# Two changes of order in a loop over tiles: the MLP's projection ahead of the attention scores on TensorE, small normalisation steps ahead of a convolution on VectorE

## The diff under test

Two calls move within a step, one on TensorE and one on VectorE. On TensorE the scores of tile tx are issued after the projection of tile tb and, in every fourth step, after the turning of the quantised rows. On VectorE the fourth portion of small operations is issued after the softmax sums and ahead of the two halves of the convolution. No operation is added or removed.

```diff
@@ -1311,12 +1311,12 @@
                 if tv is not None:
                     project_v(tv, 0)
                     project_v(tv, 1)
-                if tx is not None:
-                    scores(tx)
                 if tb is not None:
                     project(tb)
                 if k >= FX and (k - FX) % G4 == 0 and k - FX < NT:
                     turn_xq((k - FX) // G4)
+                if tx is not None:
+                    scores(tx)
                 if k >= FX and (k - FX) % G4 == 0 and (k - FX) // G4 < INT_GROUPS:
                     turn_steps((k - FX) // G4)
                 if tt is not None:
@@ -1698,10 +1698,10 @@
                 if tv is not None:
                     sums(tv)
                     invert(tv)
+                small(k, 3)
                 if n is not None:
                     conv_left(n)
                     conv_right(n)
-                small(k, 3)
                 if n2 is not None:
                     twice_silu(n2)
                 small(k, 4)
```

## The program it belongs to

```python
x = x + jnp.tanh(g_xattn[0]) * _L0_xattn_ref(_layernorm(x), ctx_1024, ctx_1024, ...)
x = x + jnp.tanh(g_ffn[0]) * _L0_ffn_ref(_layernorm(x), ...)
x = x + jnp.tanh(g_xattn[1]) * _L1_xattn_ref(_layernorm(x), ctx_1024, ctx_1024, mask, ...)   # 16 heads of 64
x = x + jnp.tanh(g_ffn[1]) * _L1_ffn_ref(_layernorm(x), ...)

def _L1_ffn_ref(x, w1, conv_w, conv_b, w2):
    h = bit_linear(x, w1)                                        # 128 -> 512, rows rounded to 8 bits
    h = depthwise_conv1d(h.transpose(0, 2, 1), conv_w, conv_b)   # 3 taps along the sequence
    h = jax.nn.silu(h.transpose(0, 2, 1))
    return bit_linear(h, w2)                                     # 512 -> 128
```

## Where the time went without the edit

| what | before |
|---|---|
| median of 3 runs | 1617.13 us (1614.43 to 1622.72) |
| the profiled execution | 1622.72 us, span 1621.1 us |
| TensorE matmul busy | 1482.4 us (91%) |
| VectorE busy | 1192.3 us (74%) |
| ScalarE busy | 993.1 us (61%) |
| GpSimd busy | 692.1 us (43%) |
| mean granted TensorE clock | 0.966 |

### Profiler output for the unedited kernel

One profiled execution on the slowest core, in us unless ns is written; L12 is line 12 of the kernel. 1 busy time (PEld: TensorE's weight loads), 2 busy tenths in 40 slices (PEclk: granted clock), 3 DMA queues, 4 the chain that ended last, 5 costly groups with the idle time before them and its releaser, 6 DMA issues.

```text
span 1621.1 us, 51864 instructions
## 1 busy us (share of the span) xinstructions
PE 1482.4 (91%) x20221; PEld 1225.1 (76%) x20221; DVE 1192.3 (74%) x3134; ACT 993.1 (61%) x1990; POOL 692.1 (43%) x605
## 2 busy tenths in 40 slices
PE   5999999999469999993889999999999999999988
PEld 3777777777369999993677777877888877888864
DVE  5687888898632222225788999989999899988876
ACT  3787877776134444442456666776667767677756
POOL 2334666676701111114675554454445444333310
PEclk9999999998689999996999999999999999999999
DMA  9999960010176677731110000000000000000000
GB/s 292 389 388 383 373 238 23 25 33 26 53 249 211 223 228 231 231 125 39 28 33 23 19 17 21 26 22 22 25 22 22 25 23 21 14 12 12 14 8 24
DMA packets 95626, 169.90 MB, mean 105 GB/s; under 512 B 11984, under 2 KB 43728, under 8 KB 95152
## 3 DMA queue, kind: packets, MB, share of 16 engines
q1 hardware_dynamic: 82800, 140.35, 26.2%
q0 software_dynamic: 11600, 26.10, 4.9%
q10 hardware_dynamic: 1008, 0.40, 0.1%
HBM read 75.71 MB, written 91.10 MB: 103 GB/s over the span
## 4 chain that ended last, share of the span: by engine, by line
PE 23%; DVE 21%; issue 6%; POOL 2%; ACT 2%; DMA 0%; DVEq 0%; ACTq 0%; POOLq 0%
PE L1psY L1169 4%; PE L1psY L1176 4%; PE L1psM L1218 3%; DVE L1sc L1596 3%; PE L1psY L1161 2%; PE L1psS L1187 2%; DVE L1den L1607 2%; PE L1psT L1210 2%; DVE L1x L1486 2%; DVE L1am L1658 1%; DVE L1psF L1629 1%; POOL L1yr L1758 1%; PE L1psT L1196 1%; DVE X L1489 1%; DVE L1hc L1637 1%
## 5 line engine op out<-in xcount | busy, mean ns | idle before, releaser
L926 ACT ACTIVATE GhT<-GpsH,Gwx 128x256 f32<-128x256 f32 x284 | 118.8, 471 | 155.9 <-PE GpsH L894 154.5
L1349 ACT ACTIVATE L1KT<-L1psY 128x512 f32<-128x512 f32 x128 | 77.6, 606 | 222.6 <-PE L1psY L1161 221.7
L1743 POOL TENSOR_TENSOR L1sc<-L1sc,L1top 128x1024 f32<-128x1024 f32 x64 | 121.8, 1904 | 213.5 <-DVE L1top L1603 213.5
L1748 POOL TENSOR_TENSOR L1sc<-L1sc,L1rden 128x1024 f32<-128x1024 f32 x64 | 121.9, 1905 | 175.6 <-DVE L1rden L1612 175.5
L792 POOL TENSOR_TENSOR L0sc<-L0sc,L0top 128x1024 f32<-128x1024 f32 x64 | 121.6, 1900 | 159.6 <-DVE L0top L550 159.5
L942 DVE TENSOR_TENSOR Gyg<-GpsY,Gwx 128x256 f32<-128x256 f32 x71 | 30.2, 425 | 194.5 <-PE GpsY L902 194.5
L1161 PE MATMUL L1psY<-L1cx,L1WK 128*128 128x128 f32 x1024 | 137.3, 278 | 12.2 <-DMA L1cx<-in_ctxT 12.2
L999 POOL DMA_DIRECT2D rows_out<-Gyg x71 | 38.5, 542 | 246.6 <-issue 246.6
L1169 PE MATMUL L1psY<-L1xnT,L1WQ 128*128 128x128 f32 x1024 | 142.6, 283 | 0.0
L1758 POOL DMA_INDIRECT L1yr<-rows_out,slot x128 | 123.5, 965 | 39.5 <-issue 24.7
L902 PEld LDWEIGHTS GpsY<-Gwx,GhT 128*128 128x128 f32 x1136 | 137.5, 192 | 3.4
(11 more groups left out here) (266 smaller groups left out, 3673.4 us busy)
## 6 DMA issues: line engine op xcount, KB each, us to landing
Gwx<-in_experts SPq DMA_DIRECT2D x71, 579.0 KB, 4.0
rows_in<-L0zero SPq DMA_DIRECT2D x1, 33792.0 KB, 93.5
rows_out<-L0zero SPq DMA_DIRECT2D x1, 33792.0 KB, 190.6
Gxg<-rows_in SPq DMA_DIRECT2D x71, 128.0 KB, 3.6
rows_out<-Gyg POOLq DMA_DIRECT2D x71, 128.0 KB, 3.8
L1cx<-in_ctxT SPq DMA_DIRECT2D x64, 64.0 KB, 1.9
out<-X SPq DMA_DIRECT2D x64, 64.0 KB, 1.7
L0ctxT<-in_ctxT SPq DMA_DIRECT2D x1, 2560.0 KB, 19.1
```

Source lines behind the costliest of these rows:

```text
L926: nc.scalar.activation(hT[:, u, m, :], psH[:, u, m, :], ACT.Gelu, bias=wx[:, w, ob1 + m:ob1 + m + 1]).then_inc(s["h_ready"], 1)
L1743: nc.gpsimd.tensor_tensor(sc[:, t % SR, :, :], sc[:, t % SR, :, :], broad(top[:, t % 2, :]), ALU.subtract).then_inc(s["shifted"], 1)
L1748: nc.gpsimd.tensor_tensor(sc[:, t % SR, :, :], sc[:, t % SR, :, :], broad(rden[:, t % 2, :]), ALU.mult).then_inc(s["probs_ready"], 1)
```

## Expected

The prediction took TensorE to bind, VectorE close behind. Its terms summed to 20 us without the exclusion, 55 with it in all, less what following waits absorb; it took 33 us more: 1650 us, range 1618 to 1688 us.

## Timing with the edit

Run time went up by 0.67%.

| | before | after |
|---|---|---|
| median | 1622.43 us (8 runs) | 1634.51 us (8 runs) |
| ratio | 1 | 1.0067, 95% interval 1.004 to 1.0095 |
| span of the profiled execution | 1621.1 us | 1627.7 us |
| first scores of layer 1 in it | 759.8 us | 754.1 us |
| sum of the 48 steps with a projection | 609.4 us | 621.4 us |

The kernel got slower by 0.67%, some 11 us. The two spans differ by less only because the part ahead of layer 1, which the diff doesn't touch, ended 5.7 us earlier in the execution profiled after. The sum of the 48 steps leaves that part out and is the cleaner measure, though it too is of one profiled execution each. A step is counted from the start of one hidden chunk (the matmul of L1247) to the start of the next. The sum grew by 12.0 us.

A forecast was written before the change was run, and what follows sets the result against it.

The forecast's parts named there:

- the waits on TensorE that were named: The MLP's projection waits for ScalarE (L1420) and VectorE's convolution (L1646), which 1.16 us of scores covered before.
- the light steps lose 0.4 us each: With the projection ahead of the scores, TensorE idles some 0.4 us in each of 12 to 24 light steps.
- 0.8 to 1.2 us in each of the 12 heavy steps: TensorE idles ahead of the projection until the convolution (L1646) ends, 0.8 to 1.2 us in each of 12 heavy steps.
- what following waits absorb: Deduction from the summed loss of 20 to 55 us for later waits that shrink; no separate size given.
- 1.3 us in as many steps as the exclusion strikes: A second small VectorE operation ahead of the convolution waits out GpSimd's normalise: about 1.3 us per step struck.
- The sum's upper end of 55 us: Loss over about 48 projection steps if the exclusion strikes in all the others; 20 us without it.
- The rival for a faster kernel: Residual runs under scores, small operations slip in before GpSimd, VectorE binds: 48 steps gain 0.3 us each, 1604 us; faster 0.07.

## Looking back

### Why the loss came, but at a third of the size forecast

The forecast was 33 us slower, 1650 us. Measured: 1622.43 us before, 1634.51 after, ratio 1.0067 (1.004 to 1.0095), 11 us. The direction was right and so were the waits on TensorE that were named; the size was wrong by a factor of three. That the measured time fell inside the range of 1618 to 1688 us is owed to the width of the range.

A step is counted here from one hidden chunk on TensorE (L1247) to the next. Of the 48 steps with a projection, 12 are heavy (VectorE rounds 128x512 elements in them, L1560), 12 have turned rows on TensorE, and 24 are light. The 12.0 us by which these steps grew are, term by term of the forecast: 6.1 us in the light steps (5 to 10 were forecast, 0.4 in each of 12 to 24): 0.4 us in each of 12 and 0.1 in each of the 12 that end a group of four; 2.0 us in the heavy steps (10 to 14); 6.6 us for a small operation shut out by GpSimd (up to 35); and 2.6 us of gain in the steps with turned rows, which the forecast did not have.

**The main cause of the loss.** The convolution on VectorE has to leave a PSUM bank before the MLP's projection on TensorE may write it. Before, 1.16 us of scores ran over that wait. The change puts the scores behind the projection and, on VectorE, small operations ahead of the convolution. In one step of eight (five of the 48) there are three of these, and the third one starts 0.04 us after GpSimd's 1.9 us normalise and is shut out until that ends (1.89 us for an operation of 0.17 us). TensorE then waits 1.52 us with projection and scores both behind it, and the step goes from 12.06 to 13.78 us. These five steps make 8.6 of the 12.0 us by which the 48 steps with a projection grew. With only that third operation put behind the convolution, 6.6 of the 12.0 us were gone and the ratio was 1.0038 (1.0019 to 1.0057). With all the small operations moved ahead of the sums, before GpSimd starts, the same steps fell to 12.45 us.

**The meeting of the two parts.** The forecast treated TensorE's part and VectorE's part as costs that add. With TensorE's order alone the kernel had the ratio 1.0014 (0.9998 to 1.003) and 3.1 us more in the 48 steps. With VectorE's order alone it had 0.9992 (0.9973 to 1.001) and 4.0 us less: there the scores still cover most of the wait (0.43 us left of 1.52), and in the heavy steps, 4.3 us shorter in all, operations that GpSimd had held up behind the convolution escape it (0.75 to 0.11 us, 1.00 to 0.36). Together the halves gave 12.0 us. Of the 12.9 us by which that exceeds their single effects added, 4.2 lie in the five steps above, where the cover is taken away as the wait grows. The largest part, 6.6 us, lies in the heavy steps: VectorE's gain of 4.3 us is lost there, and the trace shows its bias addition waiting 0.21 to 0.55 us for scores that now stand behind the convolution and the projection.

**Step: the light steps lose 0.4 us each.** Right in size, partly by luck. The forecast read 0.35 to 0.4 us of idle time ahead of the projection, a wait for ScalarE (L1420), from a step that has turned rows; that step showed 0.18 us of it and got 0.18 us shorter (13.25 to 13.07). The 12 light steps of 12.06 us went to 12.46 where no operation was shut out; the 12 others went from 12.31 to 12.42 only, and VectorE's order alone had made them shorter (12.12). With ScalarE's operation moved ahead of its tanh those of 12.46 us fell to 12.20, so 0.25 us is that wait; 0.15 us more lies in the new order itself. The two timelines of such a step show both. Before:

```profile
1140.43 0.38 PE L1247 MATMUL L1psF<-L1xiT,F_W1b 128*128 128x512 bf16 x1
...
1145.90 1.16 PE L1187 MATMUL L1psS<-L1KT,L1QT 64*64 64x64 f32 x64
...
1147.00 0.40 PE L1284 MATMUL L1psF<-F_W,L1qT 128*128 128x128 bf16 x4
...
1147.23 2.00 PE L1218 MATMUL L1psM<-L1WO,L1OT 128*128 128x128 f32 x16
```

After:

```profile
1139.37 0.38 PE L1247 MATMUL L1psF<-L1xiT,F_W1b 128*128 128x512 bf16 x1
...
1144.35 0.69 ACT L1420 ACTIVATE L1qT<-L1psM,L1nround 128x512 bf16<-128x512 f16 x1
1145.09 0.40 PE L1284 MATMUL L1psF<-F_W,L1qT 128*128 128x128 bf16 x4 [0.18 <-ACT L1qT L1420]
1145.42 1.16 PE L1187 MATMUL L1psS<-L1KT,L1QT 64*64 64x64 f32 x64
1146.51 2.05 PE L1218 MATMUL L1psM<-L1WO,L1OT 128*128 128x128 f32 x16
```

Counted from L1247, the first of the pair starts at 5.47 us before and 5.72 after; the output projection behind it starts at 6.80 before and 7.14 after. The scores follow the projection by 0.33 us, where the output projection had followed it by 0.23; that is 0.10 of the 0.15 us, and some 0.04 more comes in the output projection (2.05 us instead of 2.00). Why is not shown.

**Step that failed: 0.8 to 1.2 us in each of the 12 heavy steps (10 to 14 us).** The forecast saw TensorE idle ahead of the projection until the convolution is done, and added that to the step. The wait is there, 1.40 us in the step looked at, but these steps grew by 0.16 us on average, 2.0 us in all, and the one looked at from 13.81 to 13.83. Before, VectorE, which has no idle time in that step, and not TensorE set its length. TensorE had waited there in three other places for what comes from VectorE and ScalarE, 0.52, 0.62 and 0.17 us, and those waits are gone: 1.40 us stand in place of 1.31. (1.5 of the 2.0 us lie in three of the twelve: the first, and the last two, which had been 12.06 us long like a light step.) The prediction took TensorE as the engine that binds everywhere, from its 386 of 400 us of busy time, and added its idle time to a step that had room for it; what following waits absorb it named, but without a size for these steps. The list of waits of before, from 955 to 1545 us, has the idle time that TensorE already had, of which after has none in these places:

```profile
PE L1psM L1153 <- DVE X L1617: 5.7, 11, 0.6
PE L1psF L1247 <- ACT L1z L1414: 3.0, 18, 0.2
PE L1psY L1176 <- ACT L1QT L1354: 2.1, 4, 0.5
```

Two runs bear VectorE's part out: with VectorE's order alone these steps became shorter (13.12 to 12.77 us), and with the wait for ScalarE taken out of the changed kernel's light steps they became longer (13.29 to 13.55).

**Step that failed: 1.3 us in as many steps as the exclusion strikes, up to 24.** The forecast took it that a small VectorE operation put ahead of the convolution is shut out while GpSimd's 1.9 us normalise runs, so that the projection waits for the convolution longer. The mechanism was right and its size per step as well (a wait of 1.52 us where 1.6 was forecast; 1.32 us came back with the third operation alone put behind the convolution). The count was wrong: a second small operation was taken to be late, where two get in before GpSimd has the inversion's result (the inversion ends at 1129.07 us, GpSimd starts at 1129.15, and the two small operations had started at 1128.99 and 1129.01). Only the third, at 1129.19, is late, in 5 of 48 steps. The prediction's sum had 35 us between the case with and without it; that term measured 6.6 us, or 8.6 with what these steps lose as light ones. The sum's upper end of 55 us also needs 24 light steps, 12 heavy and 24 others, 60 where there are 48; with 48 it comes to 46 to 50.

**Step that was missed: a gain.** In the 12 steps with turned rows the scores now run while VectorE's residual (L1673) frees the bank for the turned steps; in the step looked at TensorE had waited 0.39 us for that and no longer does. They went from 13.28 to 13.07 us, 2.6 us in all; with TensorE's order alone they had 13.08.

**The rival for a faster kernel** (residual under the scores, 48 times 0.3 us, which is 14 us) came true only in its first half: VectorE waits less for the projection, but more for the scores (22.3 us in 34 waits from 955 to 1545 us). The part of it on small operations slipping in fits VectorE's order alone, 4.0 us shorter in the steps, an effect within the uncertainty of the times.

That GpSimd shuts out a small VectorE operation is told by the Trainium skill too, "SBUF — State Buffer", section "Who interferes with whom": VectorE and GpSimd share a pair of SBUF ports; when a VectorE instruction is in a mode that uses both of its port pairs, as `tensor_scalar` can be, whoever issues first has the shared pair for the whole instruction, and the other fully blocks. By that rule, the trace agrees on the third operation, a tensor_scalar: 1.89 us instead of 0.17, ended 0.03 us after GpSimd's, and 0.16 to 0.17 us for each of the three when GpSimd wasn't running. Which mode it was in no run here shows.

### What to carry to other kernels

Price a wait in the step in which it falls, and ask for each kind of step which engine sets its length: here a new wait of 1.40 us on TensorE cost 0.02 us in a step that VectorE paced, because 1.31 us of other waits went, and a new wait of 1.52 us came with 1.72 us more in one that TensorE paced. When work is moved ahead of something that another engine waits for, look at what GpSimd runs at that moment and see which operations start before it: two were free, and the third, 0.04 us late, cost 1.3 us. Try the two halves of a change alone; here the interval of each lies within 0.3% of no change, and one of them had the shorter steps.

### What the runs showed of the hardware

- A VectorE tensor_scalar on 128 x 4 elements took 1.88 to 1.89 us, instead of 0.17, when it came to start just after a GpSimd tensor_tensor of 1.90 us on SBUF; it ended with that.
- The two convolution operations, which read one of their inputs in PSUM, took 0.65 to 0.74 us each, also where they ran beside the same GpSimd instruction; none was shut out.
- What is shut out is decided by tens of ns: L1509 started 0.14 us before GpSimd's instruction and took 0.15 us, L1511 started 0.04 us after it and took 1.89 us. In the seven light steps with two small operations L1511 started 0.02 to 0.03 us ahead of it and took 0.17 us.
- A larger VectorE operation (L1653, 128x512) is held up in the same way. With the small operations ahead of the sums it started 1.18 to 1.56 us after GpSimd's instruction of 1.9 us, took 1.27 to 0.89 us, and ended 0.54 to 0.56 us behind it in all 48 steps.
